# A vision tower's group stage: row maxima ahead of the row norm, low parts ahead of the residual, expert choice at the end of a turn and its counts in the next

## The chip, the cores and the metric

The kernel runs on one core of a Trainium2 chip. Its engines are TensorE (PE in a profile; PEld its weight loads), VectorE (DVE), ScalarE (ACT), GpSimd (POOL) and SyncE (SP, which only starts transfers). Each works through its own list of instructions in order, and waits at semaphores for the others. The metric is the device time of one execution in microseconds (us); the less the better.

## The reference

64 images of 224x224 are cut into 196 patches of 768 numbers each. Three layers follow, on 64 x 198 rows of 192 numbers.

```python
# layer 1: patches to tokens, a norm over a whole image, per-head q, k, v, softmax over an image's rows
tokens = einsum('npi,di->npd', patches, W_map) + b_map          # and class token, positions
x = (tokens - mean) / sqrt(var + 1e-5) * ln_w + ln_b
tokens + softmax(q @ k.T / sqrt(16)) @ v
# layer 2: row norm, then attention over the 64 images at one position, unit q and k
attn = softmax(unit(q) @ unit(k).T * exp(min(logit_scale, log 100)))
x = x + (attn @ v * head_scale) @ out_w.T + out_b
# layer 3: row norm, gate, a shared expert, and 2 of 8 experts for each row
scores = softmax(x @ gate_w.T);  s = scores + gate_b
keep   = the 2 best of 4 groups of 2 experts;  idx = top 2 of s within keep
y = x + shared(x) + sum_k scores[idx_k] * expert[idx_k](x)
# an expert: (h1 * h3) -> swiglu with limits -> @ W2
```

## The kernel before, in words

It has three stages. The **image stage** does layer 1, two images in flight. The **group stage** does layer 2 and, of layer 3, the gate, the shared expert and the choice of experts. The **expert stage** reads the rows that were sorted by expert back from memory and runs the experts. The change is in the group stage alone.

A **tile** is 128 rows (64 images at two positions); 99 tiles make 33 **groups** of `GT` = 3. The order on each engine is written out by hand in a function `turn(i, ...)`, one for each engine. Turn i does three things at once: the attention of group i+1, the front (row norm, q, k, v) of group i+2, and the gate and shared expert of group i. Two turns stand in the body of a loop (`Fori`), with the first and last turns written outside; so each second turn begins behind a loop's branch. I call a turn whose start lies inside the body a plain turn, and the other a branch turn.

In the words of the code, the way of group i+2 through turns i and i+1 is: `rows` (DVE row norm, L1886), `rows_t` (PE transposes L809, ACT copies L1294), `qkv` (PE L819 and L822, ACT copy L1300, squares L1301, values L1303), `norms` (DVE L1892), `scales` (DVE reciprocal roots, L1898 to L1900), `unit_qk` (DVE L1905). Its q and k are then split into a high part (ACT `high_parts`, L1313) and a low part (`low_q` on DVE, L1912; `low_k` on POOL, L1583), and in the next turn transposed (`heads_t`: PE L844, copies by ACT L1319 to L1338 and by DVE L1920). `scores` (PE L862) give the row maxima (`maxima`, DVE L1928); `scores_t` 0 to 2 (PE L879, L884) give the scores again, transposed and with the maxima taken off; `exponentials` (ACT L1349), `values` (PE L896), `attended` (ACT L1356), `attended_rows` (PE L906), `divide` (DVE L1936, L1937), `project` (PE L917, L925, L933) and `residual` (DVE L1947, L1952) end the attention; `expert_rows` is the row norm of layer 3.

For group i, in the same turn: `experts_input_t` (PE L950), `input_high` (ACT L1373) and `input_low` (DVE L1973), `gate` (PE L959), `gate_logits` (DVE L2001), `shared_up` 0 to 2 (PE L979, copies by ACT L1384), `shared_product` (DVE L2064), `gate_probs`, `gate_groups` and `gate_experts` (DVE L2008 to L2029, with `ranks` L1988 to L1995), `choose` (L2036), `counts` (PE L998, L1001), `count` (POOL L1594), `read_counts` (L2044), `place` (L2052 to L2058) and `dispatch` (POOL L1604, and L1609: six scatters of rows to memory).

DVE's order in a turn, and PE's, with what stands first at the top:

```python
# DVE: heads_t, rows(i+2), input_low, maxima, gate_logits, product 0 1, gate_probs, product 2, limits,
#      gate_groups, shared_gated, gate_experts, choose, norms 0 1, divide, read_counts, norms 2,
#      scales, unit_qk, residual, low_q, place(i), expert_rows
# PE:  heads_t, experts_input_t, scores, gate, up 0, up 1, scores_t 0, up 2, scores_t 1, rows_t,
#      values 0, qkv 0, scores_t 2, values 1, qkv 1, shared_rows_t, values 2, qkv 2,
#      attended_rows 0 1, counts(i), attended_rows 2, project
```

## Time and profile before

| what | us |
|---|---|
| median of 3 executions | 3821.84 (3819.86 to 3823.04) |
| the profiled execution's own time | 3823.45 |
| its span, first to last instruction | 3821.4 |
| PE busy | 3138.8 (82%) |
| DVE busy | 2480.5 (65%) |
| ACT busy | 1975.7 (52%) |
| POOL busy | 825.0 (22%) |
| unit product (L1905) of the first group | starts at 1724.3 |
| unit product of the last group | starts at 3262 |

The busy shares are means over three stages. The group stage lies between about 1700 and 3330 us of the span; a turn is read best from one start of L1905 to the next, since this line stands once in a turn and everything of the next group hangs on it.

### The profile page before, as it was taken

Reading aid. Unit: us, or ns where it says so; the run is one execution under the profiler, and the core shown is the slowest. Engines: PE = TensorE matmul, PEld = TensorE weight load, DVE = VectorE, ACT = ScalarE, POOL = GpSimd, SP = SyncE. Lnnn points to the kernel's source line nnn. Section 1 sums busy time; section 2 is a strip of 40 time slices with the busy share of each in tenths; the row PEclk is TensorE's granted clock in tenths of the full one; section 3 lists DMA queues with packets and bytes.
Section 4 is the critical chain, followed back from the end, with each engine's and each line's share of the span. In section 5 each row is a group of like instructions: output and inputs, shape, how many; then the busy total and the mean of one; then the engine's idle time right before and its main releaser. Section 6 shows DMA issues by size and latency. Waiting matters only on the chain.

```text
span 3821.4 us, 89929 instructions
## 1 busy us (share of the span) xinstructions
PE 3138.8 (82%) x28231; PEld 2673.4 (70%) x28232; DVE 2480.5 (65%) x8313; ACT 1975.7 (52%) x5023; POOL 825.0 (22%) x804
## 2 busy tenths in 40 slices
PE   6899989998899989977778777777777778689994
PEld 5677777777777777755666666666666666488884
DVE  4666666666666666646776777777777777666662
ACT  3455555555555555535555555555555555356663
POOL 1100000000000000011222222222222222267785
PEclk8999999999999999988888888888888888799997
DMA  2101110111001110100000000000000000166667
GB/s 72 45 24 32 32 32 25 30 32 32 30 26 32 32 32 24 32 14 23 26 25 25 25 25 25 25 25 25 25 25 25 25 25 26 45 100 101 100 103 150
DMA packets 138826, 150.45 MB, mean 39 GB/s; under 512 B 19633, under 2 KB 122049, under 8 KB 138472
## 3 DMA queue, kind: packets, MB, share of 16 engines
q1 hardware_dynamic: 96904, 107.12, 10.3%
q0 software_dynamic: 40608, 40.93, 6.9%
q14 instruction: 128, 1.05, 0.1%
q10 hardware_dynamic: 1152, 0.80, 0.1%
q8 instruction: 34, 0.56, 0.1%
HBM read 85.03 MB, written 73.47 MB: 41 GB/s over the span
## 4 chain that ended last, share of the span: by engine, by line
PE 50%; DVE 31%; issue 10%; ACT 5%; DVEq 1%; POOL 1%; SPq 0%; DMA 0%; POOLq 0%; ACTq 0%
PE bank L599 7%; PE bank L1106 6%; DVE row_max L1784 5%; PE bank L819 4%; PE bank L979 3%; PE bank L697 3%; PE bank L879 3%; PE bank L703 3%; PE bank L625 2%; PE bank L884 2%; ACT work_r L1198 2%; DVE work_r L1912 2%; DVE row_max L1928 2%; PE bank L1125 2%; PE bank L686 2%
## 5 line engine op out<-in xcount | busy, mean ns | idle before, releaser
L1216 ACT ACTIVATE work<-bank 99x396 f32<-99x396 f32 x768 | 346.9, 501 | 540.4 <-PE bank L703 539.5
L1784 DVE TENSOR_REDUCE row_max<-bank 99x2 bf16<-99x396 f32 x768 | 401.0, 563 | 112.2 <-PE bank L686 107.1
L1546 POOL TENSOR_TENSOR work_r<-work,work_r 99x384 fp32r<-99x384 f32 x128 | 110.0, 875 | 1461.5 <-ACT work_r L1198 1461.5
L1641 POOL DMA_INDIRECT acc<-work x216 | 338.5, 1567 | 109.4 <-ACT work L1489 55.0
L844 PE MATMUL bank<-ident_sb,work_r 128*128 128x128 f32 x1188 | 217.4, 361 | 162.9 <-DVE work_r L1912 149.5
L697 PE MATMUL bank<-work_r 128*99 128x396 f32 x768 | 318.3, 415 | 39.5 <-DVE row_max L1784 29.6
L686 PE MATMUL bank<-work_r 128*99 128x198 f32 x1536 | 262.3, 280 | 88.4 <-DVE row_max L1784 82.4
L844 PEld LDWEIGHTS bank<-ident_sb,work_r 128*128 128x128 f32 x1188 | 197.1, 192 | 185.3 <-ACT work_r L1313 89.2
L703 PEld LDWEIGHTS bank<-neg_ident,row_max 99*99 99x99 bf16 x3072 | 266.3, 127 | 42.8
L599 PE MATMUL bank<-work 128*99 128x192 f32 x1536 | 282.8, 335 | 1.2 <-ACT work L1174 1.2
L686 PEld LDWEIGHTS bank<-work_r 128*99 128x99 f32 x1536 | 178.2, 166 | 146.1 <-DVE row_max L1784 143.5
L979 PE MATMUL bank<-w_up_hi,work_r 97*128 97x384 f32 x396 | 185.3, 517 | 111.2 <-DVE work_r L1973 80.6
L703 PE MATMUL bank<-neg_ident,row_max 99*99 99x99 bf16 x3072 | 268.7, 210 | 0.0
L1106 PE MATMUL bank<-w_up_hi,work_r 97*128 x864 | 259.4, 362 | 1.7 <-issue 1.0
L599 PEld LDWEIGHTS bank<-work 128*99 128x99 f32 x1536 | 244.3, 168 | 22.2 <-issue 18.9
L1349 ACT ACTIVATE work<-bank 64x256 f32<-64x256 f32 x594 | 227.7, 383 | 59.3 <-PE bank L884 36.2
L1594 POOL TENSOR_TENSOR counted<-counted,chosen 128x16 bf16<-128x16 bf16 x99 | 21.5, 217 | 944.6 <-PE bank L1001 939.4
L1716 DVE TENSOR_TENSOR work<-bank,work 99x384 f32<-99x384 f32 x64 | 35.7, 558 | 284.9 <-PE bank L599 284.9
L1609 POOL DMA_INDIRECT slots<-work,slot_i x198 | 193.4, 977 | 108.9 <-DVE work L2058 58.6
L979 PEld LDWEIGHTS bank<-w_up_hi,work_r 97*128 97x128 f32 x396 | 116.6, 297 | 130.1 <-DVE work_r L1973 83.5
L697 PEld LDWEIGHTS bank<-work_r 128*99 128x99 f32 x768 | 128.8, 168 | 77.0 <-DVE row_max L1784 76.0
L657 PE MATMUL bank<-ident_sb,work_r 99*128 99x99 f32 x1536 | 169.5, 252 | 2.0 <-DVE work_r L1776 1.7
(239 smaller groups left out, 7748.2 us busy)
## 6 DMA issues: line engine op xcount, KB each, us to landing
work<-in_x SPq DMA_DIRECT2D x64, 588.0 KB
work<-slots SPq DMA_DIRECT2D x216, 97.0 KB
h_dram<-work SPq DMA_DIRECT2D x64, 148.5 KB
work<-h_dram SPq DMA_DIRECT2D x198, 48.0 KB, 2.1
acc<-work SPq DMA_DIRECT2D x198, 48.0 KB
out<-acc SPq DMA_DIRECT2D x4, 2376.0 KB, 20.4
acc<-work POOLq DMA_INDIRECT x216, 3.6
slots<-work,slot_i POOLq DMA_INDIRECT x198
```

The source lines that it names most:

```text
L599: last = pe.matmul(bank[1][0:B, b * D:b * D + D], patches_t[:, c, b * B:b * B + B], w_map_sb[:, c, :], start=(b == 0 and c == 0), stop=(c ...
L686: last = pe.matmul(bank[2 + b][0:B, e * SEQ:e * SEQ + SEQ], q_bd[:, u, p, e, b * B:b * B + B], k_st[:, u, p, :], start=(e == 0), stop=True ...
L697: pe.matmul(sc[0:B, 0:2 * SEQ], k_st[:, u, p, b * B:b * B + B], q_bd[:, u, p, :, :].rearrange("p e s -> p (e s)"), start=True, stop=False, ...
L703: last = pe.matmul(sc[0:B, at:at + B], row_max[:, u, qb, 2 * p + e:2 * p + e + 1].broadcast_to([B, B]), neg_ident[0:B, 0:B], start=False, ...
L844: last = pe.transpose(bank[2 * u + n % 2][:, at * T:at * T + T], stack2[:, u, head:head + 2, :, :].bitcast(F32).rearrange("p h c d -> p (h ...
L979: last = pe.matmul(dst, lhs[:, half, u, :], by_kind(rhs, half, EXPERTS * INNER), start=(half == 0 and n == 0), stop=(half == 1 and n == 2))
L1106: last = pe.matmul(dst, lhs[:, r % 2, b, half, :], by_kind(rhs, half, at[b]), start=(half == 0 and n == 0), stop=(half == 1 and n == 2))
L1216: act.activation(probs[:, pair_slot(u, p), b, :], bank[4 + b][0:B, 0:2 * SEQ], ACT.Exp)\
L1349: last = act.activation(probs2[own, u, :, own], bank[2 * u + min(n, 1)][own, :].rearrange("p (h s) -> p h s", h=4)[:, :, own], ACT.Exp)
L1609: pool.indirect_dma_start(slots[k][:, :], bass.IndirectOffsetOnAxis(ap=slot_i[:, par, u, k:k + 1].bitcast(U32), axis=0), payload[:, par, u ...
L1641: pool.indirect_dma_start(acc[:, :], bass.IndirectOffsetOnAxis(ap=xs[:, r, b, ROW - 1:ROW].bitcast(U32), axis=0), y_x[:, r, b, :], None, c ...
L1784: dve.tensor_reduce(row_max[:, u, b, 2 * p:2 * p + 2], bank[2 + b][0:B, 0:2 * SEQ].rearrange("p (e s) -> p e s", e=2), AX.X, ALU.max).then ...
```

## The change

- `ranks` works on the three tiles with one instruction each for "greater", "equal" and the mask, in place of three each.
- DVE: `maxima` stands straight behind `heads_t`; `rows(i+2)` goes behind `gate_logits`. `low_q` stands ahead of `residual`. `gate_experts` and `choose` go behind `residual`, ahead of `expert_rows`. `read_counts` and `place` of group i-1 are done in turn i. All `norms` come behind `divide`.
- PE: `counts` of group i-1 stands ahead of `gate(i)`, and writes bank 7, not bank 5; `scores_t` 0 goes ahead of `shared_up` 0 and 1; `values` 0 and `shared_up` 2 go ahead of `rows_t`; `qkv` 0, 1 and 2 each stand later; `attended_rows` goes in one piece ahead of `qkv` 2. `shared_up` 1 waits for `read_counts`, and `project` no longer does.
- ACT: exponentials 0 ahead of the copies of `shared_up` 0 and 1, exponentials 1 ahead of that of 2, and `qkv` 1 behind `attended` and `shared_rows_t`.
- POOL: `low_k(g+2)` ahead of `count(g)`.
- Turns 0 and 1 stand outside PE's loop, which has one round less.

```diff
@@ PE turn
                 scores(i + 1)
                 if not first:
+                    if counted_before:
+                        pe.wait_ge(s_x3t, i * GT + GT)
+                        counts(i - 1)
                     gate(i)
-                    shared_up(i, 0)
-                    shared_up(i, 1)
                 scores_t(i + 1, 0)
                 if not first:
+                    shared_up(i, 0)
+                    if counted_before:
+                        pe.wait_ge(s_cnt_read, i)
+                    shared_up(i, 1)
+                scores_t(i + 1, 1)
+                values(i + 1, 1 - par, 0)
+                if not first:
                     shared_up(i, 2)
-                scores_t(i + 1, 1)
                 if front:
                     rows_t(i + 2, after=None if first else i)
-                values(i + 1, 1 - par, 0)
-                if front:
-                    qkv(i + 2, 0)
                 scores_t(i + 1, 2)
                 values(i + 1, 1 - par, 1)
                 if front:
-                    qkv(i + 2, 1)
+                    qkv(i + 2, 0)
                 if not first:
                     shared_rows_t(i)
                 values(i + 1, 1 - par, 2)
                 if front:
+                    qkv(i + 2, 1)
+                attended_rows(i + 1, range(GT))
+                if front:
                     qkv(i + 2, 2)
-                attended_rows(i + 1, (0, 1))
-                if not first:
-                    counts(i)
-                attended_rows(i + 1, (2,))
                 project(i + 1, not first)
...
@@ ACT turn
+                exponentials(i + 1, 0)
+                if not first:
                     shared_up(i, 0)
                     shared_up(i, 1)
-                exponentials(i + 1, 0)
+                exponentials(i + 1, 1)
                 if not first:
                     shared_up(i, 2)
                 if front:
                     rows_t(i + 2)
-                exponentials(i + 1, 1)
...
@@ POOL
             for g in range(GROUPS):
-                count(g)
                 if g + 2 < GROUPS:
                     low_k(g + 2)
+                count(g)
                 dispatch(g)
@@ DVE ranks
-                for r in range(GT):
-                    other = values[:, r, :][:, None, :].broadcast_to([T, n, n])
-                    own = values[:, r, :][:, :, None].broadcast_to([T, n, n])
-                    dve.tensor_tensor(cmp[:, r, :, :], other, own, ALU.is_gt)
-                    last = dve.tensor_tensor(eq[:, r, :, :], other, own, ALU.is_equal)
-                link(last)
-                for r in range(GT):
-                    last = dve.tensor_tensor(eq[:, r, :, :], eq[:, r, :, :], tri, ALU.mult)
-                link(last)
+                other = values[:, :, None, :].broadcast_to([T, GT, n, n])
+                own = values[:, :, :, None].broadcast_to([T, GT, n, n])
+                dve.tensor_tensor(cmp, other, own, ALU.is_gt)
+                link(dve.tensor_tensor(eq, other, own, ALU.is_equal))
+                link(dve.tensor_tensor(eq, eq, tri[:, None, :, :].broadcast_to([T, GT, n, n]), ALU.mult))
@@ DVE turn
                 heads_t(i + 1)
+                maxima(i + 1)
+                if not first:
+                    input_low(i)
+                    gate_logits(i)
+                    if counted_before:
+                        read_counts(i - 1)
                 if front:
                     rows(i + 2, par, loads)
                 if not first:
-                    input_low(i)
-                maxima(i + 1)
-                if not first:
-                    gate_logits(i)
+                    if counted_before:
+                        place(i - 1, 1 - par)
                     shared_product(i, (0, 1))
...
                     shared_gated(i)
+                divide(i + 1)
+                if front:
+                    norms(i + 2)
+                    scales(i + 2)
+                    unit_qk(i + 2)
+                    low_q(i + 2)
+                residual(i + 1, 1 - par, not first)
+                if not first:
                     gate_experts(i)
                     choose(i)
-                if front:
-                    norms(i + 2, (0, 1))
-                divide(i + 1)
-                if not first:
-                    read_counts(i)
...
                 expert_rows(i + 1, 1 - par, landed)
```

The order on DVE around a turn's top, in the loop's body before (L1912 is the low part of q, L2052 and L2058 the first and last instruction of `place`, L1873 and L1882 those of a row norm, L1920 the copy of the transposed heads, L1928 the maxima):

```order
L1912 TENSOR_TENSOR work_r<-work,work_r 128x12x32
...
L2052 TENSOR_TENSOR slot_s<-slot_s,chosen 128x48
...
L2058 TENSOR_REDUCE work<-slot_s 128x3x2
...
L1873 BN_STATS stats<-work 128x6 x3
...
L1920 CAST work_r<-bank 64x4x128
...
L1882 TENSOR_SCALAR work<-work,mv,rstd 128x192 x3
...
L1973 TENSOR_TENSOR work_r<-work,work_r 97x768
L1928 TENSOR_REDUCE row_max<-bank 128x8
```

And in the changed kernel, whose line numbers differ by some (L1918 the low part, L1953 and L1958 the residual, L2027 to L2038 `gate_experts` and `choose`, L1879 the row norm of layer 3, L1926 the copy, L1934 the maxima, L1979 the low part of the input):

```order
L1918 TENSOR_TENSOR work_r<-work,work_r 128x12x32
...
L1953 TENSOR_TENSOR work<-bank,work 128x192 x3
L1958 TENSOR_TENSOR work<-bank,work 128x192 x3
L2027 COPY g_keep<-g_grp 128x12 x2
...
L1993 TENSOR_TENSOR g_cmp<-g_s 128x192
L1994 TENSOR_TENSOR g_eq<-g_s 128x192
...
L2038 TENSOR_SCALAR chosen<-g_rank 128x3x8 x2
...
L1879 BN_STATS stats<-work 128x6 x3
...
L1926 CAST work_r<-bank 64x4x128 x3
L1934 TENSOR_REDUCE row_max<-bank 128x8 x3
...
L1979 TENSOR_TENSOR work_r<-work,work_r 97x768
```

`place` is gone from ahead of the row norm of layer 3 and the choice stands there; between the copy and the maxima there is no row norm any more.

The order on PE from the gate to the transposes of `rows_t`, before (L979 is `shared_up`, L879 and L884 `scores_t`, L809 `rows_t`):

```order
L959 MATMUL bank<-gate_w_sb,work 128x8 x6
...
L979 MATMUL bank<-w_up_hi,work_r 128x384
L979 MATMUL bank<-w_up_lo,work_r 128x384
L979 MATMUL bank<-w_up_hi,work_r 128x384 x2
...
L879 MATMUL bank<-work_r 128x256 x2
L884 MATMUL bank<-neg_ident,row_max 128x128 x4
...
L809 MATMUL bank<-ident_sb,work 96x128 x2
...
L896 MATMUL bank<-work 32x128 x12
```

And in the changed kernel (L956 the gate, L976 `shared_up`):

```order
L956 MATMUL bank<-gate_w_sb,work 128x8 x6
L879 MATMUL bank<-work_r 128x256 x2
L884 MATMUL bank<-neg_ident,row_max 128x128 x4
...
L976 MATMUL bank<-w_up_hi,work_r 128x384
L976 MATMUL bank<-w_up_lo,work_r 128x384
...
L896 MATMUL bank<-work 32x128 x12
L976 MATMUL bank<-w_up_hi,work_r 128x384
...
L809 MATMUL bank<-ident_sb,work 96x128 x6
```

`scores_t` 0 stands straight behind the gate, the first two up products behind it, and nothing stands any more between the third up product and the transposes of `rows_t`.

## Rows read from the trace of the kernel before

**Rows 1.** The page's head: each engine's busy time, share and count.

```profile
PE 3138.8 (82%) x28231; PEld 2673.4 (70%) x28232; DVE 2480.5 (65%) x8313; ACT 1975.7 (52%) x5023; POOL 825.0 (22%) x804
```

**Rows 2.** The line of the unit product (L1905), over all turns but the first two.

```profile
L1905 DVE TENSOR_TENSOR work<-work,rnorm x93: 551/554/561, 1811.5 to 3263.1; 128x384 f32<-128x384 f32 x93
```

**Rows 3.** Timeline of DVE over one plain turn: start, length, line, operation, names, shapes.

```profile
2101.02 1.50 DVE L1905 TENSOR_TENSOR work<-work,rnorm 128x384 f32<-128x384 f32 x3
...
2106.72 0.19 DVE L2052 TENSOR_TENSOR slot_s<-slot_s,chosen 128x48 f32<-128x48 f32 x1
...
2107.69 0.87 DVE L1873 BATCH_NORM_STATS2 stats<-work 128x6 f32<-128x192 f32 x3
...
2112.28 1.91 DVE L1920 CAST work_r<-bank 64x512 fp32r<-64x512 f32 x3
...
2118.79 0.95 DVE L1973 TENSOR_TENSOR work_r<-work,work_r 97x768 fp32r<-97x768 f32 x1
2119.77 2.88 DVE L1928 TENSOR_REDUCE row_max<-bank 128x8 bf16<-128x512 f32 x6
...
2130.38 0.35 DVE L2064 TENSOR_TENSOR work<-work,bank 128x192 f32<-128x192 f32 x1 [3.59 <-ACT work L1384]
...
2136.06 0.24 DVE L2025 COPY g_keep<-g_grp 128x12 f32<-128x12 f32 x2
...
2136.98 0.23 DVE L1988 TENSOR_TENSOR g_cmp<-g_s 128x64 f32<-128x64 f32 x1
...
2138.45 0.36 DVE L1994 TENSOR_TENSOR g_cmp<-g_cmp,g_eq 128x192 f32<-128x192 f32 x1
...
2139.41 0.55 DVE L1892 TENSOR_REDUCE norm<-work 128x24 f32<-128x384 f32 x1
...
2145.84 0.20 DVE L1898 TENSOR_SCALAR norm<-norm 128x72 f32<-128x72 f32 x1
...
2149.16 1.50 DVE L1905 TENSOR_TENSOR work<-work,rnorm 128x384 f32<-128x384 f32 x3 [0.26 <-DVE rnorm L1900]
```

**Rows 4.** Timeline of PE over the same turn; in brackets the idle time before.

```profile
2105.14 0.72 PE L844 MATMUL bank<-ident_sb,work_r 128*128 128x128 f32 x4 [4.49 <-DVE work_r L1912]
...
2113.12 0.45 PE L862 MATMUL bank<-work_r 128*64 128x64 bf16 x16 [0.39 <-DVE work_r L1920]
...
2115.10 1.50 PE L959 MATMUL bank<-gate_w_sb,work 97*128 97x8 f32 x12
2119.79 0.69 PE L979 MATMUL bank<-w_up_hi,work_r 97*128 97x384 f32 x1 [3.19 <-DVE work_r L1973]
...
2123.01 0.69 PE L979 MATMUL bank<-w_up_hi,work_r 97*128 97x384 f32 x1 [0.93 <-DVE g_s L2002]
...
2125.10 0.63 PE L879 MATMUL bank<-work_r 128*128 128x256 f32 x2
...
2127.91 0.67 PE L979 MATMUL bank<-w_up_hi,work_r 97*128 97x384 f32 x1
...
2142.23 0.81 PE L822 MATMUL bank<-w_qkv_sb,work 97*128 97x192 f32 x4
2142.88 0.82 PE L906 MATMUL bank<-ident_sb,work 128*128 128x128 f32 x6
```

**Rows 5.** Timeline of ACT over the same turn.

```profile
2137.13 2.38 ACT L1349 ACTIVATE work<-bank 64x256 f32<-64x256 f32 x6 [0.41 <-PE bank L896]
...
2143.08 0.49 ACT L1300 ACTIVATE work<-bank 128x384 f32<-128x384 f32 x1 [0.74 <-PE bank L822]
```

**Rows 6.** Timeline of DVE in the turn behind, at the loop's top.

```profile
2162.42 1.91 DVE L1920 CAST work_r<-bank 64x512 fp32r<-64x512 f32 x3 [2.03 <-issue]
```

**Rows 7.** Timeline of PE in that turn: the gate's products.

```profile
2165.69 2.73 PE L959 MATMUL bank<-gate_w_sb,work 97*128 97x8 f32 x12
```

**Rows 8.** Windows of the plain turn: length, busy time of each engine, clock, DMA.

```profile
2119.00:2129.00 10.00, 8.28 (x33) 7.49 (x34) 5.23 (x15) 3.08 (x9) 0.00 (x0) 0.51 0.00 0
2129.00:2149.00 20.00, 19.19 (x187) 15.19 (x186) 12.58 (x59) 12.28 (x35) 0.65 (x3) 0.99 0.00 0
```

More of the change, by code:

```diff
@@ L936, in last_down @@
             def last_down():
-                pe.wait_ge(s_cnt_read, GROUPS)
                 for u in range(GT):
@@ L1013, in _, with turn @@
                 qkv(0, u)
-            def turn(i, par, front, first=False):
+            def turn(i, par, front, first=False, counted_before=True):
                 for n in range(3):
@@ L1057, in _ @@
             experts_input_t(last, 0, GROUPS * GT)
+            pe.wait_ge(s_x3t, last * GT + GT)
+            counts(last - 1)
             gate(last)
+            pe.wait_ge(s_cnt_read, last)
             for u in range(GT):
@@ L1062, in _ @@
             shared_rows_t(last)
+            pe.wait_ge(s_hx, last * GT + 2)
             counts(last)
@@ L1430, in turn @@
                 if front:
+                    qkv(i + 2, par, 1)
                     qkv(i + 2, par, 2)
@@ L2144, in _ @@
             gate_logits(last)
+            read_counts(last - 1)
+            place(last - 1, 1)
             shared_product(last, range(GT))
```

38 lines of the change are left out of this document (14 added, 24 removed).

## The prediction

> **What bounds the kernel now.** I read the head of the page first, for the engines; then one line over the group stage, for the length of a turn; then one turn on DVE, PE and ACT, since the change touches nothing else. PE is busy 82% of the span and DVE 65% [rows 1]: none is busy all the time, so the turn is a chain through several. L1905 starts 93 times from 1811.5 to 3263.1 [rows 2], three times a turn some 0.47 us apart; that is 31 groups, so 30 turns in 3262.2 - 1811.5 = 1450.7 us: **48.36 us a turn**.
>
> The plain turn shown goes from 2101.02 to 2149.16 [rows 3], 48.14 us, and falls into four legs, each with one engine that is waited for:
> - A, DVE: unit product (2101.02) to the copy of the heads, L1920 (2112.28) [rows 3]: 11.26 us. Residual, low parts, `place` and a row norm stand in it back to back. PE waits 4.49 us at its start [rows 4].
> - B, DVE again: to the first of `scores_t` 0, 2125.10 [rows 4]: 12.82 us. Copy, row norm, low part, maxima; PE idles 3.19 us for the low part and 0.93 for the gate's logits [rows 4], and two up products come in between.
> - C, PE: to the end of the last `qkv`, 2142.23 + 0.81 = 2143.04 [rows 4]: 17.94 us, PE busy 19.19 of 20 us [rows 8].
> - D, ACT and DVE: to the next unit product, 2149.16 [rows 3]: 6.12 us.
>
> TensorE's clock belongs to it. From 2119 to 2129 the granted clock is 0.51 of full speed, so the lower of its two levels, 1.2 GHz, behind the idle stretch that ended at 2119.79; from 2129 on it is 0.99 [rows 4, 8].
>
> In a branch turn DVE stands still for 2.03 us at the loop's top, for no reason that the profile shows but the issue of instructions [rows 6]. The mean turn of 48.36 against a plain one of 48.14 says that such a turn takes 48.6: most of the 2.03 is won back today, since in leg B PE still waits for DVE behind it, and is back at full speed sooner after that.
>
> **The change, leg by leg (plain turn).**
>
> Leg A. `place` goes: 2107.69 - 2106.72 = -0.97. `gate_experts` and `choose` come: 2139.41 - 2136.06 = 3.35 as they are now [rows 3]. With one instruction for three, compares and mask took 2138.45 - 2136.98 = 1.47; two compares and a mask of 192 elements, each like L1994 of 192 at 0.36 (the first hidden but for about 0.28), with two hand-overs of 0.04, are 1.08: -0.4. `low_q` ahead of the residual lets PE begin the heads sooner by the residual's length; DVE does the same work in either order, and PE is not waited for here, so nothing. POOL's `low_k` keeps its place behind ACT. Sum: -0.97 + 3.35 - 0.4 = **+2.0**.
>
> Leg B. The row norm and the low part are gone from ahead of the maxima. The scores end 2115.10 less 0.1 behind the copy's start, so after 2.8 us [rows 4]; the fourth maximum, which releases `scores_t`, after 1.9 + 4 x 0.5 = 3.9 [rows 3], sooner than what PE has still to do: counts, a quarter of a microsecond, and the gate. The gate's twelve products took 1.50 at full speed [rows 4] and 2.73 in the branch turn [rows 7]. PE now idles from the end of the heads' transposes to L1920, some 4 us, and I take the lower clock: 2.8 + 0.3 for slower scores + 0.25 + 2.65 = 6.0, **-6.8**; at full speed it is 4.6, -8.2.
>
> Leg C takes over what B loses. Two up products come into it: 2125.10 - 2123.01 = 2.09 each at the lower clock [rows 4], about half at full speed. Full speed came at 2129, 6 us behind PE's last wait (2123.01). The last wait now lies before the scores, but scores and gate are tiny products; I count the 6 us from `scores_t` 0, which puts the rise into the second up product: 2.1 + 1.5, **+3.6** (from the gate on it would be 2.6). The third up product, 1.83 now across the rise of the clock (2127.91 to 2129.74), is at full speed: -0.8. `attended_rows` come ahead of the last `qkv`: six transposes take 0.82 less the 0.16 that overlaps [rows 4], so nine are +1.0, and 0.2 of wait for ACT. And a **new wait**: `rows_t` needs bank 6, free when DVE has the third product, which needs ACT's copy, which now stands behind the six exponentials of `scores_t` 1, 2.38 us [rows 5]. PE covers some 1.9 of that with `values` and the up product; the product on DVE is 0.35 [rows 3] and the copy of as many columns about the same: 1.3 with the hand-overs, and up to 1.7. Before, `scores_t` 1 stood in between. +1.5. Sum: **+5.5**.
>
> Leg D. DVE divides while PE does the last `qkv`. Left are copy and squares, 0.04 + 0.88 from 2143.04 on [rows 5], one reduction of 0.55 + 0.04, and 2149.16 - 2145.84 = 3.32 of scales [rows 3]: 4.85, **-1.3**.
>
> Moves at nothing: `read_counts` and `place` of the group before lie in DVE's wait for the up products' copies (3.59 us idle before one alone [rows 3]); POOL's `count` goes behind `low_k`, and its scatters start some 20 us later than now; POOL idles most of the turn, and the rows are overwritten by the second row norm from there. On ACT the copies of the first two up products go behind exponentials 0, and what needs them, the third up product, stands on PE behind both, `scores_t` 1 and `values`. The counts in bank 7 add one wait of the second up product, satisfied by then.
>
> Plain turn: 2.0 - 6.8 + 5.5 - 1.3 = **-0.6**. Branch turn: the 2.03 now stands in leg A with nothing behind it that waits less; 47.5 + 2.03 is 49.6, against 48.6: **+1.0**. Half of each over 29 turns: +6. The first two turns have no choice at their end, and the first has the row norm in B alone: 4.6 + 1.3 and 0.6 + 2.9 less, -9. The last turn has no row norm and no `qkv`; A is 2 longer, two up products and the wait come into C, B gives less, and the last group waits for the place of the one before: +4. Together +1. The profiled execution's own time is 3823.45, 1.6 over the median; 3821.84 + 1 is 3823.
>
> The Trainium skill (Advanced Engine Details and Errata, section Control Flow Timing) puts an always-taken branch at about 51 ns. The trace does not agree: 2.03 us stand there [rows 6]. By the page a branch turn would change by -0.6 too, and the sum would be 3821.84 - 17 - 9 + 4, about 3800.
>
> **Bounds.** Gate, first scores and both up products at full speed give -1.4 in B and -1.5 to -2 in C; the lower clock through both up products gives +0.5, and the wait at `rows_t` 1.3 to 1.7. Fusing gains between nothing and the 1.47 that the nine instructions take now. Together one turn is good for 1 us either way: 29 us.
>
> **Rivals.**
> 1. *TensorE comes back to full speed sooner* (faster). For it: behind the gap before the scores, PE now has no further wait, where it had two (3.19 and 0.93) [rows 4]. Against: the longer idle stretch ahead of it, and the gate's tiny products. If one microsecond and a bit less is at the lower clock in every turn, the time is 3823 - 29 = 3794.
> 2. *The wait at `rows_t` and the branch* (slower). PE stands idle 1.5 us in the middle of leg C, where it has none today. If the clock falls there in every second turn and stays low through the 3 to 4 us of PE work behind it, 14 x 1.7 = 24 us; with the up products all slow in branch turns, 0.5 x 14 = 7: 3854. It decides if the granted clock between `rows_t` and the first `qkv` is below one. The Trainium skill (TensorE: Matmul & The Clock Gate, section HAM oscillation) names this case: a loop whose TensorE waits come round each time starts each round slow. The trace agrees for the long gaps [rows 4, 8]; that a short one does it no row shows.
> 3. *The change doesn't do what it says*: the maxima stand first, but the scores come later than the copies end, since PE's transposes of the input wait for the same row norm. DVE then idles in B; +0.5 a turn, 3838.
>
> **Chances.** A measurement of this kernel tells 0.2%, 7.6 us, from no change. Forecast, no change: 0.36. Rival 1, and gains in part: 0.36. Rival 2: 0.22; rival 3: 0.06. So faster 0.36, same 0.36, slower 0.28. The range holds the bounds of 29 us and reaches to rivals 1 and 2: 3794 to 3853.
>
> **What would show it.** Right: L1905's successor starts every 47.5 us in plain turns and 49.6 in branch turns; `scores_t` 0 starts 19 to 20 us behind it (24.1 now); PE idle 1.3 to 1.7 us ahead of `rows_t`, released by the product on DVE; D 4.9 us. Wrong: a leg B over 7 us; a clock of 0.5 behind `rows_t`; a wait of `scores_t` 1 or `values` for ACT; POOL's scatters waited for in the row norm.

## The result, and the profile of the changed kernel

The changed kernel takes 3797.31 us (median of 5, 3792.12 to 3803.86) against 3822.1 of the kernel before (median of 5; the 3821.84 above is that of the first three): ratio 0.9936, 95% interval 0.9921 to 0.9951. It is **faster by 0.6%**, 25 us. The forecast was no change, 3823; the value lies in the range, near the 3794 of rival 1.

The page's head, and the unit product's line over the group stage, to hold against [rows 1, 2]:

```profile
PE 3121.9 (82%) x28231; PEld 2653.4 (70%) x28232; DVE 2459.1 (65%) x7917; ACT 1968.4 (52%) x5023; POOL 849.4 (22%) x804
```

```profile
L1911 DVE TENSOR_TENSOR work<-work,rnorm x99: 552/554/561, 1722.2 to 3234.9; 128x384 f32<-128x384 f32 x99
```

Busy times hardly move. The last unit product starts 28 us sooner than before (3234.9 for 3263.1). One plain turn, 2079.76 to 2124.49, on DVE and then on PE (start, length, line, shapes, idle time before):

```profile
2079.76 1.50 DVE L1911 TENSOR_TENSOR work<-work,rnorm 128x384 f32<-128x384 f32 x3
2081.17 3.12 DVE L1918 TENSOR_TENSOR work_r<-work,work_r 128x384 fp32r<-128x384 f32 x3
...
2085.93 0.24 DVE L2027 COPY g_keep<-g_grp 128x12 f32<-128x12 f32 x2
...
2088.74 0.26 DVE L2038 TENSOR_SCALAR chosen<-g_rank 128x24 bf16<-128x24 f32 x2
...
2093.34 1.91 DVE L1926 CAST work_r<-bank 64x512 fp32r<-64x512 f32 x3
...
2116.76 0.23 DVE L1942 RECIPROCAL r_den<-bank 128x12 f32<-128x12 f32 x1 [6.15 <-PE bank L906]
```

```profile
2092.87 1.23 PE L947 MATMUL bank<-ident_sb,work 128*96 128x128 f32 x6 [2.15 <-DVE work L1888]
2094.18 2.50 PE L862 MATMUL bank<-work_r 128*64 128x64 bf16 x72
...
2096.85 1.48 PE L956 MATMUL bank<-gate_w_sb,work 97*128 97x8 f32 x12
2098.19 0.48 PE L879 MATMUL bank<-work_r 128*128 128x256 f32 x2
...
2105.13 0.44 PE L976 MATMUL bank<-w_up_hi,work_r 97*128 97x384 f32 x1 [0.66 <-DVE work L2066]
...
2107.60 0.85 PE L809 MATMUL bank<-ident_sb,work 128*96 128x128 f32 x6 [1.15 <-DVE work L2066]
...
2119.05 0.81 PE L822 MATMUL bank<-w_qkv_sb,work 97*128 97x192 f32 x4
```

The branch turn behind it, 2124.49 to 2175.24, the same places:

```profile
2141.06 1.91 DVE L1926 CAST work_r<-bank 64x512 fp32r<-64x512 f32 x3 [3.09 <-issue]
...
2141.90 2.50 PE L862 MATMUL bank<-work_r 128*64 128x64 bf16 x72 [2.98 <-DVE work_r L1926]
2144.59 2.71 PE L956 MATMUL bank<-gate_w_sb,work 97*128 97x8 f32 x12
2147.15 0.78 PE L879 MATMUL bank<-work_r 128*128 128x256 f32 x2
...
2158.35 0.85 PE L809 MATMUL bank<-ident_sb,work 128*96 128x128 f32 x6 [1.81 <-DVE work L2066]
```

And the windows of both (length, busy PE, PEld, DVE, ACT, POOL, granted clock, DMA), from the input's transposes on:

```profile
2092.80:2098.20 5.40, 5.26 (x100) 4.52 (x100) 5.34 (x12) 1.77 (x4) 0.80 (x4) 0.68 0.14 36
2098.20:2124.50 26.30, 23.23 (x212) 18.99 (x211) 16.21 (x72) 14.94 (x44) 6.15 (x7) 1.00 0.07 23
...
2137.50:2151.00 13.50, 10.52 (x120) 9.52 (x121) 9.23 (x32) 4.12 (x11) 1.65 (x4) 0.50 0.07 16
2151.00:2175.20 24.20, 21.13 (x191) 17.14 (x189) 12.45 (x50) 12.76 (x38) 5.87 (x6) 1.00 0.07 25
```

Plain and branch turns have come apart: 44.7 and 50.8 us. In the plain turn the clock is at full speed (1.00) from 2098.2, before the first `scores_t`; in the branch turn it stays at 0.50 until 2151, through gate, `scores_t` 0 and into the first up product.

TensorE's idle time ahead of the scores differs too. In the plain turn it is 2.15 us, ahead of the input's transposes (L947), and none behind them. In the branch turn it is 2.17 us there and another 2.98 us ahead of the scores, since the copy comes 3.09 us late.

The four legs, as means over the 30 turns behind the first two (17 plain, 13 that begin behind a branch), from the starts of unit product, copy and `scores_t` 0 and the end of the last `qkv`; us:

| | A | B | C | D | turn |
|---|---|---|---|---|---|
| before, plain | 11.25 | 12.76 | 17.64 | 6.08 | 47.73 |
| changed, plain | 13.57 | 4.96 | 22.18 | 4.63 | 45.34 |
| before, branch | 13.45 | 12.59 | 17.31 | 5.82 | 49.18 |
| changed, branch | 16.65 | 6.09 | 23.63 | 4.63 | 51.00 |

17 x (45.34 - 47.73) + 13 x (51.00 - 49.18) = -41 + 24 = **-17**. The first two turns give -9.3 (77.9 for 87.2), the stretch ahead of the first unit product -2.1, and what lies behind the last one +2.1 (561.4 for 559.3). Sum -26, as the spans say (3795.3 - 3821.4). The -2.1 need not be the change's work: over the runs below the first unit product starts between 1722.2 and 1726.4, in a stage that no edit touches.

### The profile page after: what moved, and what is told of

Same layout as the page of the kernel before. It is cut to its first block, busy times and chain, and to the rows that moved or that the text cites. A ratio compares the mean times of both kernels' runs of the same rounds, so it can differ in the third digit from the quotient of the medians.

```text
span 3795.3 us, 89407 instructions
## 1 busy us (share of the span) xinstructions
PE 3121.9 (82%) x28231; PEld 2653.4 (70%) x28232; DVE 2459.1 (65%) x7917; ACT 1968.4 (52%) x5023; POOL 849.4 (22%) x804
## 4 chain that ended last, share of the span: by engine, by line
PE 52%; DVE 25%; issue 10%; ACT 10%; POOL 1%; DVEq 1%; SPq 0%; DMA 0%; ACTq 0%; POOLq 0%
PE bank L599 7%; PE bank L1112 6%; DVE row_max L1790 5%; PE bank L819 4%; PE bank L697 3%; PE bank L703 3%; PE bank L625 2%; PE bank L879 2%; ACT work_r L1204 2%; PE bank L976 2%; PE bank L884 2%; PE bank L1131 2%; PE bank L862 2%; PE bank L822 2%; PE bank L686 2%
## 5 line engine op out<-in xcount | busy, mean ns | idle before, releaser
L844 PE MATMUL bank<-ident_sb,work_r 128*128 128x128 f32 x1188 | 241.8, 382 | 118.9 <-POOL work_r L1589 118.9
L844 PEld LDWEIGHTS bank<-ident_sb,work_r 128*128 128x128 f32 x1188 | 210.4, 204 | 152.4 <-ACT work_r L1319 67.3
L1589 POOL TENSOR_TENSOR work_r<-work,work_r 128x384 fp32r<-128x384 f32 x99 | 124.6, 1284 | 539.4 <-ACT work_r L1319 539.4
L819 PE MATMUL bank<-w_qkv_sb,work 97*128 97x384 f32 x396 | 156.4, 519 | 18.6 <-ACT work L1309 18.0
L717 PE MATMUL bank<-work 99*32 99x198 f32 x3072 | 168.6, 337 | 0.2 <-ACT work L1222 0.2
```

What stands on the lines that cost most here:

```text
L819: pe.matmul(bank[6][:, 0:2 * D], x_t2[:, u, half, :], w_qkv2_sb[:, half, 0:2 * D], start=(half == 0), stop=(half == 1))
L844: last = pe.transpose(bank[2 * u + n % 2][:, at * T:at * T + T], stack2[:, u, head:head + 2, :, :].bitcast(F32).rearrange("p h c d -> p (h ...
```

## The experiments

"Turn" below is the mean of the same 30 turns; "low" is how much of it TensorE's clock stood at its lower level by the trace's clock records. The ratios are to the kernel before as it ran beside each group of experiments (medians of 3823.0 to 3825.0); so a difference to the change's 3797 is good to some 3 us.

| kernel | median us | turn | low a turn |
|---|---|---|---|
| before | 3822 | 48.35 | 17.1 |
| changed | 3797 | 47.79 | 15.5 |
| e1 choice ahead of `divide` | 3729.7 | 45.60 | 13.0 |
| e2 DVE's loop cut elsewhere | 3760.4 | 46.43 | 12.7 |
| e3 filler in all turns | 3848.6 | 49.38 | 16.2 |
| e4 kernel before, maxima alone | 3695.5 | 44.36 | 13.7 |
| e5 last `scores_t` ahead of `rows_t` | 3829.6 | 48.49 | 16.7 |
| e6 = e1 + e5 | 3691.4 | 44.40 | 11.5 |
| e7 = e1 + e5 + e2 | **3603.4** | 41.51 | 7.3 |
| e8 up products first | 3898.1 | 50.90 | 20.4 |
| e9 0.9 us of DVE work in plain turns | 3874.7 | 50.48 | 20.6 |
| e11 = e7 without e5 | 3655.2 | 42.88 | 8.4 |
| e12 = e7 with e8 | 3696.0 | 44.36 | 13.7 |
| e13 filler in branch turns | 3862.4 | 49.95 | 16.6 |
| e14 row norm ahead of maxima again | 3984.0 | 53.47 | 22.4 |
| e15 = e7, `place` behind two products | 3616.0 | 41.88 | 8.2 |
| e16 = e4 + e2's cut | 3671.5 | 43.61 | 12.9 |

### What each part is worth

**e4**, the kernel before with the first part of the change:

```diff
                 heads_t(i + 1)
-                if front:
-                    rows(i + 2, par, loads)
+                maxima(i + 1)
                 if not first:
                     input_low(i)
-                maxima(i + 1)
-                if not first:
                     gate_logits(i)
+                if front:
+                    rows(i + 2, par, loads)
```

> The kernel before with one part of the change alone: the maxima, the low part of the input and the gate's logits stand ahead of the row norm of the group i+2 on DVE. TensorE's order stays, with two up products ahead of the first scores_t. Theory (leg B was bound by DVE's row norm): the first up product starts at 5.8 us behind the copy in place of 7.5, scores_t 0 at 10.4 in place of 12.8, the rest as it was: 31 x 2.4 = 74 less than 3822, 3748. Rival (the gain of the changed kernel comes from TensorE's order, and the up products' low clock takes it back here): 3800 to 3822.

Measured 3695.5, ratio to before 0.9663 (0.9647 to 0.9679): 127 us less, **five times the whole change**. PE in a plain turn of it, whose copy L1920 starts at 2614.85:

```profile
2617.66 1.50 PE L959 MATMUL bank<-gate_w_sb,work 97*128 97x8 f32 x12
2620.59 0.69 PE L979 MATMUL bank<-w_up_hi,work_r 97*128 97x384 f32 x1 [1.42 <-DVE work_r L1973]
...
2624.59 0.63 PE L879 MATMUL bank<-work_r 128*128 128x256 f32 x2
```

The first up product starts 5.7 us behind the copy, as expected, and `scores_t` 0 at 9.7: leg B -3.0. Leg C is 0.9 to 1.2 shorter too, which I had not counted: the clock is back before the third up product (0.97 from 2626 to 2629), not within it.

**e14** undoes that part alone in the changed kernel.

```diff
                 heads_t(i + 1)
-                maxima(i + 1)
+                if front:
+                    rows(i + 2, par, loads)
                 if not first:
                     input_low(i)
+                maxima(i + 1)
+                if not first:
                     gate_logits(i)
                     if counted_before:
                         read_counts(i - 1)
-                if front:
-                    rows(i + 2, par, loads)
```

> The changed kernel without its first part: the row norm and the low part of the input stand ahead of the maxima again, and all else is as changed. Theory (the maxima's place is what gains; the rest of the change costs): scores_t 0 at 9.5 us behind the copy in place of 4.9 and 6.1, and, with TensorE idle for it, the up products behind it at the lower clock: 3797 + 31 x 5.3 = 3961. Rival (it gives back what it gained when put alone into the kernel before, 129 us): 3926. Rival (with the maxima undone, the rest is still worth something against the kernel before): under 3822.

Measured 3984.0, ratio to before 1.0419 (1.0402 to 1.0437): 187 us more than the change, and 162 more than before. `scores_t` 0 waits 3.29 us for DVE's maxima (4.51 in the turns whose gate ran at full speed), B is 9.5, and C is longer as well:

```profile
2853.86 0.80 PE L879 MATMUL bank<-work_r 128*128 128x256 f32 x2 [3.29 <-DVE row_max L1934]
```

So everything else in the change, without the maxima's place, makes the kernel slower than before. The theory holds, and was 23 us short.

**e1** moves the choice into DVE's idle stretch (6.15 us ahead of `divide` above):

```diff
                     shared_gated(i)
+                    gate_experts(i)
+                    choose(i)
                 divide(i + 1)
...
                 residual(i + 1, 1 - par, not first)
-                if not first:
-                    gate_experts(i)
-                    choose(i)
                 expert_rows(i + 1, 1 - par, landed)
```

> The changed kernel with the choice of experts (its two steps on DVE) moved from behind the residual to ahead of the divide, where DVE idles for about 6 us. Theory (DVE's own work sets the first leg of a turn, and TensorE's clock depends on how long TensorE stands still before the scores): leg A falls from 13.6 to 10.5 us in plain turns, so 44.7 becomes 41.6; in branch turns the scores start 3.1 us sooner too, and the clock may rise before the first scores_t instead of at 26.7 us, so 50.8 becomes 44.7 to 47.7. Sum: 31 x 3.1 = 96 less than 3797, 3701, and down to 3655 if the branch turns lose their long low stretch. Rival (the heads' transposes on TensorE, which end 11.0 us behind the unit product, take over as the bound): 31 x 2.0, 3735. Rival (the choice stands in the way of the divide there): no gain, 3797.

Measured 3729.7, 0.9758 (0.9741 to 0.9774): 68 less than the change. Leg A of plain turns is 10.79 (expected 10.5), and plain turns take 41.95. The total lies near the first rival's 3735, but not for that rival's reason, which would have taken 2.0 us from each turn: plain turns lose 3.4, branch turns 0.6. Branch turns keep 50.4: what they win in A they lose in C, 25.7 us, because the clock falls a second time at `rows_t`:

```profile
2606.71 1.01 PE L809 MATMUL bank<-ident_sb,work 128*96 128x128 f32 x6 [1.79 <-DVE work L2066]
```

```profile
2607.00:2610.50 3.50, 3.50 (x24) 3.03 (x21) 3.09 (x16) 1.25 (x4) 1.46 (x2) 0.54 0.20 64
```

That is rival 2's mechanism, and e6 below tests it. The changed kernel has it too, in 4 of its 30 turns (52.2 and 50.3 us); behind the same wait of 1.8 us its other 11 branch turns keep the clock.

**e8** puts the first two up products back ahead of `scores_t` 0 on PE, and on ACT their copies ahead of exponentials 0.

```diff
-                scores_t(i + 1, 0)
                 if not first:
                     shared_up(i, 0)
                     if counted_before:
                         pe.wait_ge(s_cnt_read, i)
                     shared_up(i, 1)
+                scores_t(i + 1, 0)
```

> The changed kernel with the first two up products back ahead of the first scores_t on TensorE, and their copies back ahead of exponentials 0 on ACT. Theory (legs B and C together are TensorE's work at the clock that it has, so the order of the two is worth nothing where the clock is the same, and the wide products raise it sooner): plain turns stay at 44.7, B near 9 and C near 17.5; branch turns come back to full speed at 23 us in place of 26.7 and lose 2 us: 3797 - 28 = 3769. Rival (scores_t first was worth a leg B that is shorter by two products, as the change has it): up to 2 x 1.2 longer a turn, 3797 + 74 = 3871.

Measured 3898.1, 1.0188 (1.0171 to 1.0205): 101 more than the change. The theory falls, and even the rival was too low. B + C is 30.7 in plain turns, where it was 27.1. PE waits 1.8 us for DVE's product ahead of `rows_t` here too, and behind it the clock falls in nearly every turn:

```profile
2705.23 0.86 PE L809 MATMUL bank<-ident_sb,work 128*96 128x128 f32 x6 [1.79 <-DVE work L2066]
```

```profile
2706.40:2709.80 3.40, 3.40 (x39) 2.69 (x36) 1.57 (x7) 1.28 (x5) 0.60 (x1) 0.50 0.10 33
```

### The wait ahead of `rows_t`

**e5** swaps two calls on PE; `scores_t` 2 needs only exponentials 1:

```diff
+                scores_t(i + 1, 2)
                 if front:
                     rows_t(i + 2, after=None if first else i)
-                scores_t(i + 1, 2)
```

> The changed kernel with the last scores_t on TensorE moved from behind the transposes of rows_t to ahead of them, so that TensorE has work where it now waits for DVE's third product. Theory (the wait ahead of rows_t is paid in full in each turn, and in the turns of 52.2 and 50.3 us the clock falls there too): 1.15 us less in plain turns, 1.8 in branch turns, and the four longer turns go: 3797 - 16 - 26 - 14 = 3741. Rival (the wait only moves, to the copies of rows_t ahead of the first qkv or to the exponentials): 3790 to 3797.

Measured 3829.6 (median of 10, 3806.8 to 3833.4), 1.0002 (0.9988 to 1.0017), 32 **more** than the change; even the lowest of the ten lies above all five of the change. The wait is gone (0.19 us are left), and one turn takes the 43.8 us that the theory asks for. In the other 29 the clock now stays low until 24 to 29 us behind the unit product, so B is 6.0 in plain turns too. The wait in the branch turn from 2719.61 on, and the low stretch of the plain turn ahead of it (from 2672.56 on) and of that turn itself:

```profile
2754.39 0.86 PE L809 MATMUL bank<-ident_sb,work 128*96 128x128 f32 x6 [0.19 <-DVE work L2066]
```

```profile
2686.70:2697.00 10.30, 10.00 (x117) 9.53 (x118) 9.19 (x35) 3.95 (x11) 1.65 (x4) 0.50 0.04 10
...
2734.60:2748.20 13.60, 11.04 (x120) 10.57 (x121) 10.42 (x38) 3.38 (x9) 1.65 (x4) 0.50 0.02 5
```

**e6** has e1's and e5's edits.

> The changed kernel with both edits: the choice ahead of the divide, and the last scores_t ahead of rows_t. Against the choice alone (3729.7, plain turns 41.8, branch turns 50.3). Theory (in the branch turns of that kernel TensorE's clock falls a second time behind the wait at rows_t, at 32.4 us): plain turns 40.7, branch turns lose the 1.8 of wait and the 2 of slow products behind it, 46.5: 3730 - 16 x 1.1 - 14 x 3.8 = 3659. Rival (the second fall comes whatever stands there): 3730 - 31 x 1.2 = 3692.

Measured 3691.4, 0.9653 (0.9637 to 0.9669): 38 less than e1. The number is the rival's, the mechanism is the theory's: leg C of branch turns falls from 25.7 to 22.9, and no turn has a second fall behind `rows_t` any more. But half of the plain turns gain the 0.9 (41.0 us), and in the others the clock falls at the gate (41.9 to 45.0), so their mean stays, 41.97.

### The branch

**e2** keeps every instruction and its order, and cuts DVE's loop at another place. `upper` is the turn up to `shared_gated`, `lower` the rest:

```diff
             with dve.Fori(1, (GROUPS - 2) // 2) as i:
-                turn(i * 2, 0, i + 2, i * 96)
-                turn(i * 2 + 1, 1, i + 2, i * 96 + 96)
+                lower(i * 2, 0, True, i * 96)
+                upper(i * 2 + 1, 1, i + 2)
+                lower(i * 2 + 1, 1, True, i * 96 + 96)
+                upper(i * 2 + 2, 0, i + 3)
```

> The changed kernel with DVE's loop body cut at another place: the branch lies ahead of the divide, where DVE waits for TensorE anyway, and not at the top of a turn. The same instructions in the same order. Theory (the 3.1 us at the loop's top lengthens TensorE's idle stretch before the scores, and this keeps the clock at half speed for 10 us more): all turns become plain ones of 44.7 us, 14 x 6.0 = 84 less than 3797, 3713 or a little under. Rival (the stall costs its own length and nothing more; the slow clock of branch turns has another cause): 14 x 3.1 = 43 less, 3754. Rival (the stall is not the branch's, or it comes back at the new place in full): 3797.

Measured 3760.4, 0.9839 (0.9822 to 0.9855): 37 less, near the first rival. The stall hides: A is 13.52 in all turns. But every third turn still takes 50.2 to 50.5, and these slow turns alternate between the first and the second place in the loop's body, so no engine's branch makes them. Three starts of the unit product in a row (turns of 44.85 and 50.48); the gate in each; and the windows from the gate's end to the turn's end:

```profile
2592.94 1.03 DVE L1911 TENSOR_TENSOR work<-work,rnorm 128x384 f32<-128x384 f32 x2
...
2637.79 1.03 DVE L1911 TENSOR_TENSOR work<-work,rnorm 128x384 f32<-128x384 f32 x2
...
2688.27 1.03 DVE L1911 TENSOR_TENSOR work<-work,rnorm 128x384 f32<-128x384 f32 x2
```

```profile
2609.72 1.49 PE L956 MATMUL bank<-gate_w_sb,work 97*128 97x8 f32 x12
...
2654.84 2.71 PE L956 MATMUL bank<-gate_w_sb,work 97*128 97x8 f32 x12
```

```profile
2610.90:2637.80 26.90, 23.40 (x213) 19.16 (x212) 16.51 (x74) 14.88 (x44) 6.10 (x7) 1.00 0.07 23
...
2657.40:2688.30 30.90, 27.57 (x211) 22.94 (x211) 15.63 (x71) 15.10 (x44) 5.87 (x6) 0.84 0.06 20
```

The two turns hold the same work in the same order, with leg A equal to 0.01 us. They differ by 5.6 us: 0.2 lie in leg D, where the branch now stands, and the rest in B and C, by the clock and the waits that grow with it (1.86 for 1.06 ahead of `rows_t`). **So the same turn costs 44.85 or 50.48 us by TensorE's clock, and a sum with one clock for all turns can't give both.** The Trainium skill (TensorE: Matmul & The Clock Gate, Part 1: The HAM clock gate) says that the gate judges activity in a rhythm that runs freely beside the program, so that the point of the change varies with where the work falls in it; these two turns agree.

**e7**: e1, e5 and e2 together.

> As the last, and DVE's loop is cut ahead of the divide instead of at a turn's top. Theory (the stall at the top, 3.1 us, and the slow clock that it brings are all that sets a branch turn apart): every turn becomes a plain one of 40.7: 3730 - 30 x (45.6 - 40.7) = 3583. Rival (the cut moved alone gave 46.4 a turn with every third turn at 50.4 in place of 44.8, so the slow stretch comes back in some turns whatever the stall): a third of the turns 4 us longer, 3623.

Measured 3603.4, 0.9416 (0.9400 to 0.9431): 219 us less than before, 194 less than the change, and the best of all, midway between theory (3583) and rival (3623). Most turns are 40.98 and 41.25, with the clock low only at their head; in five of the 30 it falls a second time (41.9 to 45.1):

```profile
2553.70:2566.00 12.30, 8.48 (x63) 7.68 (x65) 11.61 (x36) 9.14 (x22) 3.77 (x3) 0.72 0.12 28
2566.00:2594.60 28.60, 25.78 (x287) 21.63 (x287) 22.25 (x90) 16.38 (x48) 6.92 (x10) 1.00 0.10 30
```

**e11** takes e5's edit out of e7 again.

> The kernel with both edits and the cut, with the last scores_t back behind rows_t, so that TensorE again stands still ahead of rows_t for DVE's third product. Theory (the wait costs its 1.1 us, and the clock does not fall at it where all else keeps TensorE busy): 3603 + 31 x 0.9 = 3631. Rival (the clock falls behind this wait as it did in the branch turns of the kernel with the choice alone): a turn 41.8 + 3.5 in some or all turns, 3660 to 3740.

3655.2, 0.9558 (0.9541 to 0.9575), 52 more, between theory (3631) and rival (3660 up): 1.37 a turn. More than half of the turns take 41.6 to 42.1 us, with a wait of 1.06, nine take 43.1, and in four of 46 us the clock falls behind the wait, as the rival has it. The wait is dear, but only where the rest keeps the clock up; in e5 the same edit bought nothing.

**e12** puts the up products first in e7.

> The kernel with both edits and the cut, with the first two up products back ahead of the first scores_t and their copies ahead of exponentials 0. In the changed kernel this order cost 100 us. Theory (what it costs is the wait for DVE and ACT that it opens: DVE's maxima and low part are 0.8 us late for the up products, and ACT's exponentials 1 are late for TensorE behind them, with a fall of the clock where these waits are long): B + C 1.5 to 3 us more a turn, 3603 + 31 x 2.2 = 3671. Rival (order is worth nothing at a steady clock): 3603 to 3610. Rival (the full 3.1 us a turn as in the changed kernel): 3700.

3696.0, 0.9660 (0.9643 to 0.9677): 2.85 us a turn. That is within the theory's 1.5 to 3 us, but nearer to the second rival's 3700, and the run doesn't tell the two apart. A second low stretch comes into each turn (low 13.7 for 7.3).

**e16** cuts the loop of e4, between `choose` and the first `norms`, as e2 cuts the changed kernel's.

> The kernel before with the maxima ahead of the row norm (3695.5, turns of 43.9 and 44.9) and DVE's loop cut ahead of the divide. Theory (with the order of before, the stall at the top is mostly hidden behind up products that wait for nothing else): the branch turns become plain ones, 3695 - 14 x 1.05 = 3680. Rival (the cut shifts the turns against the clock, and slow stretches come where there were none): 3700 to 3760.

3671.5, 0.9603 (0.9587 to 0.9619), 24 less than e4, where the theory has 15: beside the order of before the stall costs far less than the 88 us between e6 and e7.

### What moves the clock

**e9** puts three linked copies of 192 elements on DVE ahead of `heads_t`, in plain turns only.

```diff
                 front = loads is not None
+                for _ in range(late):
+                    link(dve.tensor_copy(g_cmp[:, :, :], g_eq[:, :, :]))
```

> The changed kernel with three more copies of 192 elements on DVE, 1.1 us in all, ahead of the copy of the heads in plain turns only. Theory (a turn costs what TensorE's clock makes of it: in plain turns the clock is back before the scores' end only because the idle stretch ahead of them is short enough): leg A of plain turns 14.7, and the clock stays low through both up products as in branch turns, 44.7 becomes 48.5 to 49: 3797 + 14 x 4 = 3853. Rival (1.1 us of work on the chain costs 1.1 us): 3797 + 15 = 3812.

Measured 3874.7, 1.0123 (1.0105 to 1.0141), above theory and rival. The copies move the heads' copy by 0.86 us (A is 14.44 for 13.58), not 1.1; so it is **77 us for 14 x 0.86 = 12 us of work**. In these turns the gate takes 2.7 us too, and low is 20.6 a turn.

**e3** puts twelve transposes of the identity, which nothing reads, ahead of the input's transposes in all turns; **e13** does that in branch turns only, with twelve more ahead of the scores, behind ACT's copies of the input.

```diff
                 pe.wait_ge(s_v2, evicted)
+                for n in range(12):
+                    pe.transpose(bank[7][:, 3 * T:4 * T], ident_sb[:, :], ident_sb[:, :])
```

> The changed kernel with twelve more transposes of the identity on TensorE, into columns that nothing reads, in the gap between the heads' transposes and those of the gate's input. Nothing else is touched. Theory (the clock falls because TensorE stands still there): the clock does not fall at 13 us behind the unit product; in branch turns scores_t 0 starts 1.2 us sooner and leg C is 21.7 in place of 23.5, so 3 us less in each of 16 branch turns, 3797 - 48 = 3749; plain turns change by less than half a us. Rival (the clock falls or stays low because of the tiny products of scores and gate): the clock is as before, and the time is 3797 or up to 10 more, since 12 transposes are longer than the gap of plain turns by some tenths.

> The changed kernel with twelve transposes that nothing reads ahead of the transposes of the gate's input and twelve ahead of the scores, on TensorE, in branch turns only, where TensorE otherwise stands still for 2 and 3 us. Theory (the long slow stretch of branch turns, to 26.7 us behind the unit product, comes from TensorE standing still ahead of the scores): with the gaps filled the clock is back at or before scores_t 0, the gate takes 1.5 in place of 2.7 us and the up products half: 50.8 becomes 47.6 to 48.2, 3797 - 14 x 2.9 = 3757, if the plain turns between keep their 44.7. Rival (what decides is how much TensorE does in scores and gate, not the gap): 3797 or some us more.

Both theories fall, and both times lie above what their rivals allow or name: 3848.6 (1.0068; 1.0051 to 1.0085) and 3862.4 (1.0107; 1.0082 to 1.0132). In e3 the fall 13 us behind the unit product is gone from plain turns, as its theory has it, and the first five of them take 44.4 to 44.8 us; but in those behind, all but the last, the clock falls at other places, and they take 47.4 to 50.4. e13's branch turn, with filler (L942) in the gaps, and its windows:

```profile
2855.38 1.47 PE L942 MATMUL bank<-ident_sb 128*128 128x128 f32 x12
...
2859.46 1.53 PE L942 MATMUL bank<-ident_sb 128*128 128x128 f32 x12 [0.72 <-ACT work L1300]
2862.51 0.45 PE L862 MATMUL bank<-work_r 128*64 128x64 bf16 x16 [1.52 <-DVE work_r L1934]
...
2864.74 2.71 PE L961 MATMUL bank<-gate_w_sb,work 97*128 97x8 f32 x12
```

```profile
2854.40:2864.60 10.20, 6.75 (x117) 5.62 (x116) 6.30 (x25) 4.36 (x11) 0.00 (x0) 1.00 0.19 46
2864.60:2871.50 6.90, 6.90 (x43) 6.62 (x43) 6.04 (x28) 2.52 (x7) 0.85 (x4) 0.51 0.00 0
```

The clock does stay up through the filler and the scores, and then falls in the middle of TensorE's work, as the gate begins. So the gap ahead of the scores is not the sole cause; here a row of scores, counts and gate, with gaps of 0.7 to 1.5 us before it, was enough. And the plain turns between change to 48.7 as their neighbours shift.

**e10** is e7 with the low part of q where it was:

```diff
                     unit_qk(i + 2)
-                    low_q(i + 2)
                 residual(i + 1, 1 - par, not first)
+                if front:
+                    low_q(i + 2)
```

> The kernel with both edits and DVE's loop cut ahead of the divide (3603.4, all turns 41.0 to 41.3), with the low part of q back behind the residual. Theory (the prediction put this move at nothing, because DVE does the same work in either order; here, where DVE's leg has no choice in it, the heads' transposes on TensorE are as late as DVE, so it counts): the heads' transposes start 1.75 us later, leg A 10.8 becomes 11.5 to 12.5: 3603 + 31 x 1.2 = 3640. Rival (nothing, as predicted): 3603.

The median is 3643 (0.9485; 0.9410 to 0.9560), but the four executions lie between 3597 and 3666, so the time says nothing sure; and the rows come from the slowest of them. There leg A falls to 10.12 from 10.80, though PE starts the heads 1.15 us later (idle 4.12 for 2.97), and B rises to 5.6 from 4.4. What the two main profiles show is surer: on DVE the low part takes 2.65 us behind the residual (kernel before) and 3.12 ahead of it (changed kernel). Why, no run tells: only 0.04 us of it is a wait for ACT's high part. "Nothing" was wrong by 0.5 us to the bad side in leg A.

**e15** is e7 with the place of the group before moved:

```diff
-                    if counted_before:
-                        place(i - 1, 1 - par)
                     shared_product(i, (0, 1))
+                    if counted_before:
+                        place(i - 1, 1 - par)
```

> The kernel with the choice ahead of the divide, the last scores_t ahead of rows_t and DVE's loop cut ahead of the divide (3603.4, turns of 41.0 and 41.3), with the place of the group before moved from ahead of the first two shared products to behind them. TensorE idles 1.07 us in it ahead of the third up product, for the first product on DVE, which stands behind the place. Theory: 1.0 us less a turn, 3603 - 31 = 3572. Rival (the exponentials 1 on ACT, which end at 23.6, are then waited for by the last scores_t): 0.3 to 0.6 a turn, 3585 to 3594.

3616.0, 0.9459 (0.9443 to 0.9475), 13 **more** than e7. The wait ahead of the third up product is gone or down to 0.4 us, and the best turns take 40.4; but the clock falls in the gate of others, which take 42 to 45:

```profile
2564.69 2.04 PE L956 MATMUL bank<-gate_w_sb,work 97*128 97x8 f32 x12
```

```profile
2565.20:2572.20 7.00, 7.00 (x35) 6.72 (x35) 6.40 (x30) 2.82 (x8) 0.63 (x3) 0.52 0.06 14
```

## Why the prediction was wrong, step by step

The sum came to +1 us, the measurement to -25. By its own terms, plain turn: A +2.0 (measured +2.3), B -6.8 (-7.8), C +5.5 (+4.5), D -1.3 (-1.45); sum -0.6 (**-2.4**). Branch turn +1.0 (**+1.8**). First two turns -9 (-9.3), last +4 (+2.1), the stretch ahead of all turns not counted (-2.1).

- **The step that failed** is TensorE's clock: "I take the lower clock" in leg B, and "I count the 6 us from `scores_t` 0, which puts the rise into the second up product", for all turns alike. Its ground, "PE now idles from the end of the heads' transposes to L1920, some 4 us", does not hold in plain turns: 2.15 us are idle, then the input's transposes run up to the scores. For branch turns the clock is right in B (6.09 for 6.0, the gate 2.71), and comes back in the first up product, not the second. In plain turns it was back before `scores_t` 0: gate 1.48, `scores_t` 0 at 1.6 us for the 2.8 of before, both up products 2.2 for the 3.6 counted. Plain turns came out 1.8 below the sum: 17 x 1.8 = 31 us.
- **Rival 1** named this, and its 3794 is near. That is luck in part: it has the gain in every turn and for another reason, "no further wait". Plain turns gained more, and branch turns lost 13 x 0.8 = 10 us against the sum. That the shorter idle stretch is what brings the clock back sooner is likely by e9, where 0.86 us more of it loses the clock, but not shown alone: filling the stretch (e3, e13) moved the fall elsewhere.
- **The branch term** had the right sign and was 0.8 small: DVE's stall is 3.04 to 3.38 us where it was 1.99 to 2.44. The traces show what goes with it: instructions being loaded. In each of the 13 stalls of the kernel before stands one transfer of 8 KB on the instruction queue, in each of the 13 of the changed kernel two; so it is in all eleven traces with a stall (one transfer: 1.96 to 2.84 us; two: 3.04 to 3.41). First the stall at 2160.4 of the kernel before, then that at 2137.9 of the changed one, with the queue's transfers, MB and share:

```profile
q14 instruction: 1, 0.01, 1.9%
```

```profile
q14 instruction: 2, 0.02, 2.2%
```

No run changes this alone, so the link is argued. e9's three copies made two transfers into one: its branch stalls are 2.4 to 2.8 us.
- **Leg A**: the choice was sized right; the +0.3 over the sum is the low part of q, put at nothing (3.12 us for 2.65).
- **A wait put at nothing**: the third up product waits 0.66 us in plain turns for DVE's first product (line at 2105.13), which stands behind `place`; in most turns of e7 it is 1.1 to 1.4. e15 takes it away.
- **The wait at `rows_t`** is there, 1.15 in plain and 1.81 in branch turns, around the forecast's 1.3 to 1.7. Rival 2, that the clock falls at it, happens in 4 turns of 30, and in all branch turns once A is shorter (e1; e6 undoes it). Rival 3 did not come: the scores start 0.84 us behind the copy's start, as before.
- **D and the first two turns** came as worked out: 4.63 for 4.85, and -9.3 for -9.
- **What the forecast never asked** is whether the parts belong together. e4, e14 and e1 say: the maxima's place is worth 127 us, or 187 inside the change; the choice on leg A costs 68. DVE's idle 6 us ahead of `divide` was the place for it.
- Beside the sum stood 3800, for a branch that costs next to nothing. It lies nearer to 3797, yet not for that reason: 3.0 to 3.4 us stand at the branch, and e2 and e7 show what they cost.

Open: what the clock gate counts. That the same turn runs at either clock is shown; which turn gets which I can't derive.

## What to carry to other kernels

Time the parts of a reordering apart: here one part gave 127 us and the rest took 102 back. Put work into an engine's idle stretch, and not on the leg for which others wait, even if it fits the code better there. Where TensorE's clock falls once a turn, any edit shifts the turns against it: a wait removed can cost 32 us (e5), and 0.9 us of work in every second turn 77 (e9). So judge a set of such edits and not each by itself: alone the three of e7 give -68, -37 and +32 us, together -194.

## What the runs showed of the hardware

- Two turns with the same instructions, and leg A equal to 0.01 us, took 44.85 and 50.48 us, with TensorE's mean clock from the end of the gate on at 1.00 of full speed in one and 0.84 in the other (e2).
- The clock fell in the middle of work without a gap, in the gate's twelve products, behind scores and counts (e13, e15).
- DVE stands still for 2.0 to 3.4 us at the loop's top behind a branch, with one 8 KB transfer of instructions in the shorter stalls (up to 2.8 us) and two in the longer (from 3.0 us). All but 0.2 us is hidden if the branch lies where DVE waits for TensorE anyway (e2, A 13.52 in all turns, D 4.82 for 4.63). The Trainium skill (Advanced Engine Details and Errata, section Control Flow Timing) has about 51 ns for an always-taken branch; the traces don't agree.
